# Layer 4's choice of tokens and its shared expert, in one stage instead of two

## The chip, the cores and the metric

One core of a Trainium2 chip runs the whole kernel. Its engines are TensorE (PE, matrix products, with its weight loads shown apart as PEld), VectorE (DVE), ScalarE (ACT), GpSimd (POOL) and SyncE (SP, which issues most transfers). The metric is the device time of one execution in microseconds, as the median of several runs.

## What is computed

The reference is a network of four layers on 4096 tokens of width 128. The change lies in the feed-forward part of the last one, in which each of 16 experts chooses its 512 best tokens and one shared expert sees all of them:

```python
scores = jax.nn.sigmoid(h @ gate_w.T)                    # 4096 x 16
cap = math.ceil(T / E * TOP_K)                           # 512
topk_score, topk_ids = jax.lax.top_k(scores.T, cap)
xin = h[topk_ids]
...
out = jnp.zeros_like(h).at[topk_ids.reshape(-1)].add(flat)
shared = jax.nn.silu(jnp.einsum('bsd,fd->bsf', x, sh_gate_w)) * jnp.einsum('bsd,fd->bsf', x, sh_up_w)
shared = jnp.einsum('bsf,df->bsd', shared, sh_down_w)    # hidden size 256
return out + shared
```

## The kernel before

The kernel is a row of stages. A stage is a block in which every engine has a program of its own, written out by hand; the engines meet only at semaphores, and each stage ends in a barrier of all engines. Within one engine the order of the code is the order of the work. `choice_experts` (L3240) runs the last feed-forward part in three stages.

`choice_route_stage` gets the scores of the 4096 tokens as a tile of 128 partitions by 16 experts by 32 tiles (a tile is 128 tokens) and, for each expert, the value of its last chosen score. DVE marks what is above it and what equals it, counts the first, and PE multiplies: `total` (how many are above), `within` (a causal matrix, the rank among the equals inside a tile) and `tiles` (the sum of each tile). `before_tiles` (L2889) turns these into ranks with a scan. DVE fixes which equals still fit, PE makes a second pair of products from the final mask, and a second `before_tiles` gives each chosen token its slot. Two small tiles result: `place` (slot modulo 32) and `part` (slot divided by 32), in bf16. DVE waits after each step for its own result (`link`), so the chain runs one step after the other. ACT does nothing in this stage.

`shared_and_slots_stage` does two things side by side. The shared expert runs in 16 units, 8 blocks of 512 tokens by 2 halves of the hidden size: PE makes gate and up (`project`), ACT applies silu, DVE multiplies the two (`product`, the tile `h`), PE makes four down products (`down`), and DVE copies the sum of a block out after its second half (`take`). The token lists need, for each of the 32 tiles, two comparisons on DVE (`marks`: a mask of 256 and a one-hot of 512 values a partition), two scalings on ACT (`weigh`: the tiles `values`) and 16 small products on PE (`gather`, into `tokenp`). Two tiles go with each unit. `unrolled_pipeline` writes the turns: in turn t DVE does the marks of unit t, the product of unit t-1 and the take of unit t-4; ACT does silu and then weigh of unit t; PE does project of t, gather of t-1, down of t-2. Rings of 4 (marks, values), 3 (silu, h) and 2 (gate, up) tiles limit how far one engine can run ahead: the marks of tile t wait for the gather of tile t-4 (semaphore `used`), up of unit n for the product of unit n-2. SP loads a table of numbers and the three shared weights at the stage's start, then writes the tokens and, once DVE has copied them (`score`), the scores to a table in memory. At the end DVE copies the token sums, PE spreads them and DVE writes the token list (`token`).

`chosen_experts_stage` then fetches the rows of the chosen tokens and runs the 16 experts.

In rows of the profile the digits of some names are left out (`f_score`, `f_part`), and the tiles of the two stages begin with `f3r_` and `f3t_`.

Of the kernel before, what the change touches and what calls it, by code (L numbers as in the profile page):

```python
# [6 lines left out]
F32 = mybir.dt.float32  # L7
# [2816 lines left out]
def choice_route_stage(nc, on, name, experts, capacity, score, least, combine, place, part):  # L2824

    ctx, sb, pb, sem = scope(nc)
    with ctx:
        mask, equal, rank, order = (sb(f"{name}_{w}", [P, experts, TILES]) for w in ("mask", "equal", "rank", "order"))
        count, need = sb(f"{name}_count", [P, experts]), sb(f"{name}_need", [P, experts])
        slot, low = (sb(f"{name}_{w}", [P, experts, TILES], I32) for w in ("slot", "low"))
        total_ps = pb(f"{name}_totalp", [P, experts])
        within_ps, tiles_ps = (pb(f"{name}_{w}", [P, experts, TILES]) for w in ("withinp", "tilesp"))
        S = {w: sem(f"{name}_{w}") for w in ("chain", "rest", "final")}
        block = ctx.enter_context(nc.Block())

        @block.tensor
        def _(pe):
            pe.wait_ge(S["rest"], 3)
            nc.tensor.matmul(total_ps[:, :], on.ones[:, :], count[:, :], start=True, stop=True)
            nc.tensor.matmul(within_ps[:, :, :], on.causal[:, :], equal[:, :, :], start=True, stop=True)
            nc.tensor.matmul(tiles_ps[:, :, :], on.ones[:, :], equal[:, :, :], start=True, stop=True)\
                .then_inc(S["final"], 1)
            pe.wait_ge(S["rest"], 4)
            nc.tensor.matmul(within_ps[:, :, :], on.causal[:, :], equal[:, :, :], start=True, stop=True)
            nc.tensor.matmul(tiles_ps[:, :, :], on.ones[:, :], equal[:, :, :], start=True, stop=True)\  # L2850
                .then_inc(S["final"], 1)

        @block.vector
        def _(dve):
            done = {w: 0 for w in ("chain", "rest")}

            def link(ins, w="chain"):

                done[w] += 1
                ins.then_inc(S[w], 1)  # L2860
                dve.wait_ge(S[w], done[w])

            def wide(a):
                return a.unsqueeze(2).broadcast_to([P, experts, TILES])

            nc.vector.memset(order[:, :, :], 1.0)
            last = wide(least[:, :].bitcast(F32))
            link(nc.vector.tensor_tensor(mask[:, :, :], score[:, :, :], last, ALU.is_gt), "rest")
            link(nc.vector.tensor_tensor(equal[:, :, :], score[:, :, :], last, ALU.is_equal), "rest")
            link(nc.vector.tensor_reduce(count[:, :], mask[:, :, :], AX.X, ALU.add), "rest")  # L2870
            dve.wait_ge(S["final"], 1)

            link(nc.vector.tensor_scalar(need[:, :], total_ps[:, :], -1.0, float(capacity), ALU.mult, ALU.add))
            before_tiles(nc, link, order, rank, tiles_ps, within_ps)
            link(nc.vector.tensor_tensor(rank[:, :, :], rank[:, :, :], wide(need[:, :]), ALU.is_le))
            link(nc.vector.tensor_tensor(equal[:, :, :], equal[:, :, :], rank[:, :, :], ALU.mult))
            link(nc.vector.tensor_tensor(equal[:, :, :], mask[:, :, :], equal[:, :, :], ALU.add), "rest")
            link(nc.vector.tensor_tensor(combine[:, :, :], equal[:, :, :], score[:, :, :], ALU.mult))
            dve.wait_ge(S["final"], 2)
            before_tiles(nc, link, order, rank, tiles_ps, within_ps)  # L2880
            link(nc.vector.tensor_scalar(slot[:, :, :], rank[:, :, :], -1.0, None, ALU.add))
            link(nc.vector.tensor_scalar(low[:, :, :], slot[:, :, :], SLOT_ROWS - 1, None, ALU.bitwise_and))
            link(nc.vector.scalar_tensor_tensor(mask[:, :, :], low[:, :, :], 1.0, equal[:, :, :], ALU.add, ALU.mult))
            link(nc.vector.tensor_scalar(place[:, :, :], mask[:, :, :], -1.0, None, ALU.add))
            link(nc.vector.tensor_scalar(low[:, :, :], slot[:, :, :], 5, None, ALU.arith_shift_right))
            link(nc.vector.tensor_copy(part[:, :, :], low[:, :, :]))


def before_tiles(nc, link, order, rank, tiles_ps, within_ps):  # L2889
# [9 lines left out]
    link(nc.vector.tensor_tensor(rank[:, :, :], rank[:, :, :], within_ps[:, :, :], ALU.add))  # L2899


def shared_and_slots_stage(nc, on, name, dram, experts, slot_chunks, chunks, place, part, combine, token, table):
# [8 lines left out]
    with ctx:  # L2911
        number = sb(f"{name}_number", [P, P + 1])
# [535 lines left out]
```

## Time and profile before

| | us |
|---|---|
| median of 3 runs | 2207.02 |
| lowest and highest of them | 2199.60, 2208.49 |
| the profiled execution | 2191.64 |
| its span | 2189.9 |
| choice stage, first DVE step to last | 1861.03 to 1884.34 |
| shared stage, first DVE step to the token list | 1885.28 to 1943.20 |

Over the whole span PE is busy 1745.0 us (80%), DVE 1182.9 (54%), ACT 835.5 (38%) and POOL 494.7 (23%). The profile is one execution, so times inside it are compared with each other, and only their difference is carried over to the median. Busy shares say nothing on which engine a stage waits for; for that the timeline of the stage, the waits and the windows (busy time of each engine in a stretch, with the TensorE clock that was granted) are read.

### The profile page before, as it was taken

Reading aid. Unit: us, or ns where it says so; the run is one execution under the profiler, and the core shown is the slowest. Engines: PE = TensorE matmul, PEld = TensorE weight load, DVE = VectorE, ACT = ScalarE, POOL = GpSimd, SP = SyncE. Lnnn points to the kernel's source line nnn. Section 1 sums busy time; section 2 is a strip of 40 time slices with the busy share of each in tenths; the row PEclk is TensorE's granted clock in tenths of the full one; section 3 lists DMA queues with packets and bytes.
Section 4 is the critical chain, followed back from the end, with each engine's and each line's share of the span. In section 5 each row is a group of like instructions: output and inputs, shape, how many; then the busy total and the mean of one; then the engine's idle time right before and its main releaser. Section 6 shows DMA issues by size and latency. Waiting matters only on the chain. (4 is left out here: it accounts for less than half of the span.)

```text
span 2189.9 us, 45885 instructions
## 1 busy us (share of the span) xinstructions
PE 1745.0 (80%) x18718; PEld 1241.9 (57%) x18718; DVE 1182.9 (54%) x2644; ACT 835.5 (38%) x1485; POOL 494.7 (23%) x539
## 2 busy tenths in 40 slices
PE   4897973899997772389998999999378886679893
PEld 2675552667775662257775666666256665345552
DVE  8554458878761003446753555655576663743433
ACT  6343443355553332124443223332155654332222
POOL 0321015135652335100000000000021110027883
PEclk9899977799998987679999999999699998789997
DMA  1000001400001542100013223222100000224554
GB/s 46 5 3 13 1 5 33 117 3 13 18 14 50 152 133 71 31 1 3 3 31 100 93 95 88 95 93 92 45 1 1 2 2 1 53 87 107 123 106 108
DMA packets 109885, 111.62 MB, mean 51 GB/s; under 512 B 20088, under 2 KB 78968, under 8 KB 109688
## 3 DMA queue, kind: packets, MB, share of 16 engines
q1 hardware_dynamic: 92536, 81.46, 12.3%
q0 software_dynamic: 17152, 27.35, 5.7%
q8 instruction: 145, 2.38, 0.4%
q14 instruction: 52, 0.43, 0.1%
HBM read 89.08 MB, written 24.40 MB: 52 GB/s over the span
## 5 line engine op out<-in xcount | busy, mean ns | idle before, releaser
L2702 DVE TENSOR_TENSOR f2e_prod<-f2e_upp,f2e_silu 128x512 f32<-128x512 f32 x136 | 94.0, 691 | 159.7 <-PE f2e_upp L2624 146.8
L2665 ACT ACTIVATE f2e_silu<-f2e_gatep 128x512 f32<-128x512 f32 x136 | 81.2, 597 | 254.6 <-PE f2e_gatep L2620 254.5
L1809 DVE TENSOR_REDUCE a_tops<-a_top 128x6 f32<-128x768 f32 x128 | 122.3, 955 | 53.9 <-PE a_top L1608 53.2
L1684 ACT ACTIVATE a_probs<-a_score 128x768 f32<-128x768 f32 x128 | 103.7, 810 | 105.4 <-PE a_score L1598 105.4
L2027 POOL MEMSET a_one_of<- 128x128 f32 x1 | 0.2, 204 | 599.7 <-POOLq L69 599.7
L1745 POOL TENSOR_SCALAR_AFFINE_SELECT a_probs<-a_probs 128x512 f32<-128x512 f32 x128 | 81.3, 635 | 173.6 <-ACT a_probs L1684 173.3
L3136 POOL DMA_INDIRECT f_sums<-f3e_scaled,f3e_given x64 | 100.6, 1572 | 31.0 <-issue 17.4
L1572 PE MATMUL a_score<-a_qkT,a_kM 32*128 32x256 f32 x512 | 91.5, 433 | 20.1 <-ACT a_probs L1684 19.5
L3192 ACT ACTIVATE f3e_silu<-f3e_gatep,f3e_w_bias 128x512 f32<-128x512 f32 x64 | 44.0, 687 | 145.4 <-PE f3e_upp L3162 145.4
L1584 PE MATMUL a_top<-a_kM,a_qkT 32*128 32x256 f32 x512 | 97.4, 458 | 2.0 <-DVE a_kM L1831 2.0
L993 DVE TENSOR_REDUCE a2a_tops<-a2a_top 128x6 f32<-128x768 f32 x64 | 61.4, 959 | 67.6 <-PE a2a_top L838 52.9
L2634 PEld LDWEIGHTS f2e_downp<-f_down,f2e_h 128*128 128x128 f32 x576 | 75.4, 191 | 34.2 <-issue 33.3
L3125 POOL DMA_INDIRECT f3e_xg<-f_table,f3e_taken x64 | 61.9, 966 | 126.3 <-DVE f3e_taken L3206 106.0
L2713 DVE TENSOR_TENSOR f2e_h<-f2e_prod,f2e_weight 128x512 f32<-128x512 f32 x128 | 87.2, 682 | 3.0 <-DMA f2e_weight<-f_rows 3.0
L2425 PE MATMUL f1e_hiddenp<-f1e_xT,f1e_w 128*128 128x256 f32 x192 | 55.8, 442 | 39.9 <-DMA f1e_w<-f_rows,f_w_row 34.7
L2477 DVE TENSOR_TENSOR f1e_y<-f1e_downp,f1e_w 128x256 f32<-128x256 f32 x24 | 10.2, 425 | 141.2 <-PE f1e_downp L2435 141.2
L2634 PEld LDWEIGHTS f2e_downp<-v_sb,f2e_h 128*128 128x128 f32 x512 | 67.1, 191 | 32.9 <-issue 28.2
L3218 DVE SCALAR_TENSOR_TENSOR f3e_h<-f3e_upp,f3e_w_bias,f3e_silu 128x512 f32<-128x512 f32 x64 | 48.1, 751 | 63.7 <-ACT f3e_silu L3192 63.7
L929 ACT ACTIVATE a2a_probs<-a2a_score 128x768 f32<-128x768 f32 x64 | 51.9, 811 | 80.0 <-PE a2a_score L828 80.0
L2036 POOL TENSOR_TENSOR a_sqk<-a_tk,a_wk 128x1024 f32<-128x1024 f32 x16 | 37.7, 2357 | 194.2 <-ACT a_tk L2300 194.2
L3170 PE MATMUL f3e_downp<-f3e_w_down,f3e_h 128*128 128x128 f32 x512 | 61.4, 278 | 19.4 <-DVE f3e_h L3218 19.4
L2634 PE MATMUL f2e_downp<-f_down,f2e_h 128*128 128x128 f32 x576 | 75.8, 275 | 0.5 <-DVE f2e_h L2713 0.5
(524 smaller groups left out, 4863.7 us busy)
## 6 DMA issues: line engine op xcount, KB each, us to landing
f2e_weight<-f_rows SPq DMA_DIRECT2D x256, 128.0 KB, 2.9
f_rows<-in_f_w SPq DMA_DIRECT2D x2, 2048.0 KB
f3e_w_gate<-in_f_gate SPq DMA_DIRECT2D x16, 256.0 KB, 2.7
f3e_w_up<-in_f_up SPq DMA_DIRECT2D x16, 256.0 KB, 3.2
f3e_w_down<-in_f_down SPq DMA_DIRECT2D x16, 256.0 KB, 3.4
f1e_x<-f_sorted_x SPq DMA_DIRECT2D x24, 128.0 KB, 2.3
f_sorted_y<-f1e_y SPq DMA_DIRECT2D x24, 128.0 KB, 2.0
x_sb<-in_x SPq DMA_DIRECT2D x8, 256.0 KB, 5.1
```

Of the source, the lines that this page charges most:

```text
L993: nc.vector.tensor_reduce(tops[:, :, lo:lo + 2].rearrange("p a c -> p c a"), banks.rearrange("p c (a k) -> p c a k", k=P), AX.X, ALU.max)\
L1572: nc.tensor.matmul(blocks(i)[:, 0:3:2, :], k[r, 0:P], q[r, :], start=True, stop=True)
L1584: nc.tensor.matmul(top_ps[:, c, 0:SEQ], qt[r, P:SEQ], kt[r, :], start=True, stop=True)
L1684: nc.scalar.activation(out, score_ps[:, :, 0:CW].rearrange("p c (a q) -> p c a q", q=P), ACT.Exp, scale=softmax_scale).then_inc(S["exp"], 1)
L1745: nc.gpsimd.affine_select(out=diagonal, in_=diagonal, compare_op=ALU.is_ge, fill=0.0, base=0, pattern=[[0, 4], [1, P]], channel_multiplier ...
L1809: nc.vector.tensor_reduce(tops[:, :, lo:lo + 2].rearrange("p a c -> p c a"), banks.rearrange("p c (a k) -> p c a k", k=P), AX.X, ALU.max)\
L2634: ins = nc.tensor.matmul(down_ps[i % 2][:, t, :], h[n % 3][:, t * P:(t + 1) * P], w_sb["down"][q], start=(q == 0 and t == 0), stop=(q == U ...
L2665: nc.scalar.activation(silu[n % 3][:, :], gate_ps[n % 2][:, :], ACT.Silu).then_inc(S["silu"], 1)
L2702: nc.vector.tensor_tensor(prod[n % 2][:, :], up_ps[n % 2][:, :], silu[n % 3][:, :], ALU.mult)\
L2713: nc.vector.tensor_tensor(h[n % 3][:, :], prod[n % 2][:, :], weight[m % 4][:, :], ALU.mult)\
L3125: nc.gpsimd.indirect_dma_start(out=xg[k][:, c, :], out_offset=None, in_=table, in_offset=bass.IndirectOffsetOnAxis(ap=taken[k][:, c:c + 1] ...
L3136: nc.gpsimd.indirect_dma_start(out=sums, out_offset=bass.IndirectOffsetOnAxis(ap=given[k][:, c:c + 1], axis=0), in_=scaled[k][:, c, :], in ...
```

## The change

`choice_route_stage` is gone. Its steps stand in `shared_and_slots_stage`, which now gets the scores and the last chosen values and makes `place` and `part` itself.

- DVE runs the chain of the choice with the products of units 0 to 6 and the takes of the first two blocks written in between. The copy of the scores is gone: the step that masks the scores writes them in the other order at once. Then come, for units 7 to 15, the marks of three tiles, the product of the same unit and the take of unit n-2, and behind them the marks of the last five tiles.
- ACT runs weigh of unit n and then silu of unit n; before it was silu and then weigh. Units 0 to 6 have no tiles.
- PE makes the first three products of the choice, project of units 0 to 2, the second pair of the choice, and then its turns as before (project of n, gather of n-1, down of n-2). At the end it is down of 14, gather of 15, down of 15, gather of the last five tiles.
- The token sums and their spreading use the PSUM tiles of `within` and `tiles`, and `total` uses a corner of the second down tile.
- The transfers on SP are the same, in the same order.

```diff
-    PER_UNIT = TILES // UNITS
+    FIRST, PER_UNIT = 7, 3
...
+        token_ps = within_ps[:, 0:GROUPS, :].rearrange("p g (v c) -> p g v c", v=2)
...
+        total_ps = down_ps[1][:, 0, 0:experts]
...
+        MARKS = [range(0)] * FIRST + [range(n * PER_UNIT, (n + 1) * PER_UNIT) for n in range(UNITS - FIRST)]
+        MARKS.append(range((UNITS - FIRST) * PER_UNIT, TILES))
...
-            unrolled_pipeline([(marks, 0), (product, 1), (take, 4)], UNITS)
...
+            before_tiles(nc, link, order, rank, tiles_ps, within_ps)
+            product(0, 0)
+            link(nc.vector.tensor_tensor(rank[:, :, :], rank[:, :, :], wide(need[:, :]), ALU.is_le))
+            link(nc.vector.tensor_tensor(equal[:, :, :], equal[:, :, :], rank[:, :, :], ALU.mult))
+            product(1, 1)
+            link(nc.vector.tensor_tensor(equal[:, :, :], mask_of[:, :, :], equal[:, :, :], ALU.add), "rest")
+            nc.vector.tensor_tensor(score[:, :, :], equal[:, :, :].rearrange("p e t -> p t e"),
+                                    score_of[:, :, :].rearrange("p e t -> p t e"), ALU.mult).then_inc(S["score"], 1)
+            product(2, 0)
+            dve.wait_ge(C["final"], 2)
+            before_tiles(nc, link, order, rank, tiles_ps, within_ps)
+            product(3, 1)
...
+            product(6, 0)
+            take(3, 1)
+            EARLY = 7
+            for n in range(EARLY, UNITS):
+                for t in MARKS[n]:
+                    marks(t)
+                product(n, n % 2)
+                take(n - 2, n % 2)
+            for t in MARKS[UNITS]:
+                marks(t)
+            take(UNITS - 1, 1)
...
-            unrolled_pipeline([(silus, 0), (weigh, 0)], UNITS)
+            for n in range(UNITS):
+                weigh(n, n % 2)
+                silus(n, n % 2)
+            weigh(UNITS, 0)
...
-            unrolled_pipeline([(project, 0), (gather, 1), (down, 2)], UNITS)
+            for n in range(UNITS):
+                project(n, n % 2)
+                if n >= 1:
+                    gather(n - 1, 0)
+                if n == 2:
+                    counts(1)
+                if n >= 2:
+                    down(n - 2, 0)
+            for n in range(UNITS - 2, UNITS):
+                down(n, 0)
+                gather(n + 1, 0)
```

On PE, the choice's products and the first units stood like this before, with two stage ends (the branches) between them:

```order
L2844 MATMUL f3r_totalp<-f3r_count,ones 128x16
L2845 MATMUL f3r_withinp<-f3r_equal,causal 128x512
L2846 MATMUL f3r_tilesp<-f3r_equal,ones 128x512
L2849 MATMUL f3r_withinp<-f3r_equal,causal 128x512
L2850 MATMUL f3r_tilesp<-f3r_equal,ones 128x512
L2832 UNCONDITIONAL_BRANCH
L3015 UNCONDITIONAL_BRANCH
L3024 MATMUL f3t_gatep0<-xnT_sb,f3t_w_gate 128x512
L3028 MATMUL f3t_upp0<-xnT_sb,f3t_w_up 128x512
L3024 MATMUL f3t_gatep1<-xnT_sb,f3t_w_gate 128x512
L3028 MATMUL f3t_upp1<-xnT_sb,f3t_w_up 128x512
L3036 MATMUL f3t_tokenp<-f3t_values0,f3t_onehot0 32x32 x16
```

The second pair stands right behind the first, and no projection before the second branch.

In the changed kernel, from the first pair on, one stage holds them all:

```order
L3016 MATMUL f3t_withinp<-f3t_equal,causal 128x512
L3017 MATMUL f3t_tilesp<-f3t_equal,ones 128x512
L3028 MATMUL f3t_gatep0<-xnT_sb,f3t_w_gate 128x512
L3032 MATMUL f3t_upp0<-xnT_sb,f3t_w_up 128x512
L3028 MATMUL f3t_gatep1<-xnT_sb,f3t_w_gate 128x512
L3032 MATMUL f3t_upp1<-xnT_sb,f3t_w_up 128x512
L3028 MATMUL f3t_gatep0<-xnT_sb,f3t_w_gate 128x512
L3032 MATMUL f3t_upp0<-xnT_sb,f3t_w_up 128x512
L3016 MATMUL f3t_withinp<-f3t_equal,causal 128x512
L3017 MATMUL f3t_tilesp<-f3t_equal,ones 128x512
L3053 MATMUL f3t_downp0<-f3t_w_down,f3t_h0 128x128 x4
L3028 MATMUL f3t_gatep1<-xnT_sb,f3t_w_gate 128x512
```

The projections of units 0 to 2 moved ahead of the second pair, the last of which (up of unit 2) waits for DVE's product of unit 0.

On ACT, a unit in the steady part of the shared stage began with silu and went on with the scalings of two tiles:

```order
L3000 ACTIVATE f3t_silu0<-f3t_gatep1 128x512
L3009 ACTIVATE f3t_values2<-f3t_mask2 128x16x16
L3010 ACTIVATE f3t_values2<-f3t_mask2,f3t_number 128x16x16
L3009 ACTIVATE f3t_values3<-f3t_mask3 128x16x16
L3010 ACTIVATE f3t_values3<-f3t_mask3,f3t_number 128x16x16
L3000 ACTIVATE f3t_silu1<-f3t_gatep0 128x512
```

In the changed kernel the three pairs of unit 7 (and of every unit behind it) come first and its silu last:

```order
L3001 ACTIVATE f3t_values0<-f3t_mask0 128x16x16
L3002 ACTIVATE f3t_values0<-f3t_mask0,f3t_number 128x16x16
L3001 ACTIVATE f3t_values1<-f3t_mask1 128x16x16
L3002 ACTIVATE f3t_values1<-f3t_mask1,f3t_number 128x16x16
L3001 ACTIVATE f3t_values2<-f3t_mask2 128x16x16
L3002 ACTIVATE f3t_values2<-f3t_mask2,f3t_number 128x16x16
L2992 ACTIVATE f3t_silu1<-f3t_gatep1 128x512
L3001 ACTIVATE f3t_values3<-f3t_mask3 128x16x16
```

Silu moved from the front of its unit to the end, behind the scalings that wait for the marks of the same unit.

On DVE, the steady part before had the marks of one unit and then the product of the unit ahead of it:

```order
L2959 TENSOR_TENSOR f3t_mask2<-f3_part,f3t_number_bf 128x256
L2963 TENSOR_TENSOR f3t_onehot2<-f3_place,f3t_number_bf 128x512
L2959 TENSOR_TENSOR f3t_mask3<-f3_part,f3t_number_bf 128x256
L2963 TENSOR_TENSOR f3t_onehot3<-f3_place,f3t_number_bf 128x512
L2973 TENSOR_TENSOR f3t_h1<-f3t_upp0,f3t_silu1 128x512
```

In the changed kernel, at unit 7, six comparisons are followed by the product of the same unit and by the take of unit 5:

```order
L2909 TENSOR_TENSOR f3t_mask0<-f3t_part,f3t_number_bf 128x256
L2913 TENSOR_TENSOR f3t_onehot0<-f3t_place,f3t_number_bf 128x512
L2909 TENSOR_TENSOR f3t_mask1<-f3t_part,f3t_number_bf 128x256
L2913 TENSOR_TENSOR f3t_onehot1<-f3t_place,f3t_number_bf 128x512
L2909 TENSOR_TENSOR f3t_mask2<-f3t_part,f3t_number_bf 128x256
L2913 TENSOR_TENSOR f3t_onehot2<-f3t_place,f3t_number_bf 128x512
L2923 TENSOR_TENSOR f3t_h1<-f3t_upp1,f3t_silu1 128x512
L2930 COPY g_sb<-f3t_downp0 128x512
L2909 TENSOR_TENSOR f3t_mask3<-f3t_part,f3t_number_bf 128x256
```

The product now reads the silu of the unit whose marks stand right ahead of it.

## Rows read from the trace of the kernel before

**Rows 1.** The timeline, DVE, choice stage: start, length (us), engine, line, operation, [idle <-releaser].

```profile
1867.88 0.17 DVE L2873 TENSOR_SCALAR f3r_need<-f3r_totalp 128x16 f32<-128x16 f32 x1 [4.38 <-PE f3r_tilesp L2846]
...
1871.67 0.69 DVE L2875 TENSOR_TENSOR f3r_rank<-f3r_rank,f3r_need 128x512 f32<-128x512 f32 x1
...
1883.91 0.43 DVE L2886 CAST f_part<-f3r_low 128x512 bf16<-128x512 int32 x1
```

**Rows 2.** The timeline, PE, the second pair of products in the choice.

```profile
1873.87 2.07 PE L2849 MATMUL f3r_withinp<-f3r_equal,causal 128*128 128x512 f32 x2 [6.10 <-DVE f3r_equal L2877]
...
1875.73 1.91 PE L2850 MATMUL f3r_tilesp<-f3r_equal,ones 128*128 128x512 f32 x2
```

**Rows 3.** Windows: stretch, length, busy time (x instructions) of each engine, clock, DMA share, GB/s.

```profile
745.00:768.00 23.00, 16.29 (x86) 14.33 (x85) 1.27 (x3) 6.26 (x16) 7.08 (x8) 0.80 0.51 144
1600.00:1612.00 12.00, 8.03 (x119) 5.51 (x115) 8.80 (x22) 8.05 (x20) 2.24 (x2) 1.00 0.00 0
1861.00:1885.00 24.00, 7.99 (x10) 2.78 (x10) 14.90 (x25) 0.00 (x0) 0.00 (x0) 0.58 0.00 0
1900.00:1937.00 37.00, 37.00 (x496) 22.11 (x496) 33.40 (x65) 23.16 (x59) 0.00 (x0) 1.00 0.01 2
```

**Rows 4.** The timeline, the first work of the shared stage, DVE and PE.

```profile
1885.28 0.60 DVE L2950 COPY f3t_score<-f_combine 128x512 f32<-128x512 f32 x1 [0.94 <-PEq L69]
...
1887.08 0.18 DVE L2952 CAST f3t_number_bf<-f3t_number 128x32 bf16<-128x32 f32 x1 [1.20 <-DMA f3t_number<-in_f_number]
...
1888.97 2.08 PE L3024 MATMUL f3t_gatep<-xnT_sb,f3t_w_gate 128*128 128x512 f32 x2 [11.32 <-DMA f3t_w_down<-in_f_shared_down]
```

**Rows 5.** The timeline, PE, one unit of the shared stage and the next gate.

```profile
1904.03 1.02 PE L3024 MATMUL f3t_gatep<-xnT_sb,f3t_w_gate 128*128 128x512 f32 x2
...
1904.89 1.02 PE L3028 MATMUL f3t_upp<-xnT_sb,f3t_w_up 128*128 128x512 f32 x2
...
1905.84 0.40 PE L3036 MATMUL f3t_tokenp<-f3t_values,f3t_onehot 128*32 128x32 bf16 x32
...
1906.17 1.16 PE L3047 MATMUL f3t_downp<-f3t_w_down,f3t_h 128*128 128x128 f32 x8
...
1907.17 1.02 PE L3024 MATMUL f3t_gatep<-xnT_sb,f3t_w_gate 128*128 128x512 f32 x2
```

**Rows 6.** The timeline, DVE, the last steps of the shared stage.

```profile
1941.86 0.28 DVE L2985 COPY f3t_whole<-f3t_tokenp 128x128 f32<-128x128 f32 x1
...
1942.97 0.23 DVE L2990 CAST f_token<-f3t_spreadp 128x64 uint32<-128x64 f32 x1 [0.58 <-PE f3t_spreadp L3055]
```

**Rows 7.** The timeline, DVE, one unit of the shared stage.

```profile
1903.05 0.42 DVE L2959 TENSOR_TENSOR f3t_mask<-f_part,f3t_number_bf 128x256 bf16<-128x256 bf16 x1 [0.58 <-PE f3t_tokenp L3036]
...
1904.00 0.42 DVE L2959 TENSOR_TENSOR f3t_mask<-f_part,f3t_number_bf 128x256 bf16<-128x256 bf16 x1
...
1904.93 0.68 DVE L2973 TENSOR_TENSOR f3t_h<-f3t_upp,f3t_silu 128x512 f32<-128x512 f32 x1
...
1905.53 0.68 DVE L2980 COPY g_sb<-f3t_downp 128x512 f32<-128x512 f32 x1
```

**Rows 8.** The timeline, ACT, one unit of the shared stage.

```profile
1905.09 0.60 ACT L3000 ACTIVATE f3t_silu<-f3t_gatep 128x512 f32<-128x512 f32 x1 [1.14 <-PE f3t_gatep L3024]
...
1905.58 0.41 ACT L3009 ACTIVATE f3t_values<-f3t_mask 128x256 bf16<-128x256 bf16 x1
...
1905.89 0.50 ACT L3010 ACTIVATE f3t_values<-f3t_mask,f3t_number 128x256 bf16<-128x256 bf16 x1
...
1906.29 0.41 ACT L3009 ACTIVATE f3t_values<-f3t_mask 128x256 bf16<-128x256 bf16 x1
```

**Rows 9.** DMA issues of 1850 to 1960: size, median us from issue to landing.

```profile
f_table<-f3t_score SPq DMA_DIRECT2D x1, 256.0 KB, 13.0
```

**Rows 10.** The timeline, PE, 128x128 products at the end of the attention stage.

```profile
1854.61 3.67 PE L2254 MATMUL a_tkp<-a_u,a_wvT 128*128 128x128 f32 x16 [1.12 <-ACT a_u L2306]
```

More of the change, by code:

```diff
@@ L2821 @@
 SLOT_ROWS = 32
[L2824 to L2886, printed above, removed]
@@ L2899, in before_tiles, with shared_and_slots_stage @@
     link(nc.vector.tensor_tensor(rank[:, :, :], rank[:, :, :], within_ps[:, :, :], ALU.add))
-def shared_and_slots_stage(nc, on, name, dram, experts, slot_chunks, chunks, place, part, combine, token, table):
+def shared_and_slots_stage(nc, on, name, dram, experts, slot_chunks, chunks, score_of, least, token, table):
     PARTS = slot_chunks * P // SLOT_ROWS
@@ new lines, in _, with link, wide, marks @@
+            done = {w: 0 for w in ("chain", "rest")}
+            def link(ins, w="chain"):
+                done[w] += 1
+                ins.then_inc(C[w], 1)
+                dve.wait_ge(C[w], done[w])
+            def wide(a):
+                return a.unsqueeze(2).broadcast_to([P, experts, TILES])
+            def marks(t):
+                if t >= RING:
+                    dve.wait_ge(S["used"], t - RING + 1)
+                nc.vector.tensor_tensor(mask[t % RING][:, :, :],
+                                        part[:, :, t:t + 1].broadcast_to([P, experts, PARTS]),
+                                        number_bf[:, 0:PARTS].unsqueeze(1).broadcast_to([P, experts, PARTS]),
+                                        ALU.is_equal).then_inc(S["mask"], 1)
+                nc.vector.tensor_tensor(onehot[t % RING][:, :, :],
+                                        place[:, :, t:t + 1].broadcast_to([P, experts, SLOT_ROWS]),
+                                        number_bf[:, :].unsqueeze(1).broadcast_to([P, experts, SLOT_ROWS]),
+                                        ALU.is_equal).then_inc(S["onehot"], 1)
@@ L2981, in take @@
                         .then_inc(S["taken"], 1)
-            unrolled_pipeline([(marks, 0), (product, 1), (take, 4)], UNITS)
+            nc.vector.memset(order[:, :, :], 1.0)
+            last = wide(least[:, :].bitcast(F32))
+            link(nc.vector.tensor_tensor(mask_of[:, :, :], score_of[:, :, :], last, ALU.is_gt), "rest")
+            link(nc.vector.tensor_tensor(equal[:, :, :], score_of[:, :, :], last, ALU.is_equal), "rest")
+            link(nc.vector.tensor_reduce(chosen_of[:, :], mask_of[:, :, :], AX.X, ALU.add), "rest")
@@ new lines, in _ @@
+            before_tiles(nc, link, order, rank, tiles_ps, within_ps)
+            product(3, 1)
+            link(nc.vector.tensor_scalar(slot[:, :, :], rank[:, :, :], -1.0, None, ALU.add))
+            link(nc.vector.tensor_scalar(low[:, :, :], slot[:, :, :], SLOT_ROWS - 1, None, ALU.bitwise_and))
+            product(4, 0)
+            take(1, 1)
+            link(nc.vector.scalar_tensor_tensor(mask_of[:, :, :], low[:, :, :], 1.0, equal[:, :, :], ALU.add, ALU.mult))
+            link(nc.vector.tensor_scalar(place[:, :, :], mask_of[:, :, :], -1.0, None, ALU.add))
@@ new lines, in _ @@
+            product(5, 1)
+            link(nc.vector.tensor_scalar(low[:, :, :], slot[:, :, :], 5, None, ALU.arith_shift_right))
+            link(nc.vector.tensor_copy(part[:, :, :], low[:, :, :]))
+            product(6, 0)
[8 more added lines that the diff above has]
+                marks(t)
@@ L3031, in gather @@
             def gather(n, k):
[L3032 removed]
+                for t in MARKS[n]:
                     pe.wait_ge(S["onehot"], t + 1)
@@ L3045, in down @@
                     pe.wait_ge(S["taken"], i - 1)
+                if c == 0 and i == 1:
+                    pe.wait_ge(C["need"], 1)
                 for t in range(TPB):
```

61 lines of the change are left out of this document (30 added, 31 removed).

## The prediction

> **What bounds the kernel now.** I read the timeline of the stretch that the change touches first, then the windows of the same stretch, then who waited for whom. The end of the program is no help here: the chain that ended last is the final block's, and every stage ends in a barrier, so the whole time is the sum of stage lengths, and what the change is worth is what it takes off the time from the start of the choice to the token list. Everything behind that point moves along unchanged.
>
> The choice stage is one chain on DVE. Its fifth step waits 4.38 us for three products on PE, and what follows is a row of dependent steps [rows 1]; a second pair of products costs another 3.8 us on PE before the chain can go on, from 1873.87 to 1877.64 [rows 2]. ACT has nothing to do there and PE is busy 7.99 us of 24, at a mean granted clock of 0.58, mostly its lower level of 1.2 GHz [rows 3]. The shared stage then begins: a strided copy of the scores, a wait of 1.20 us for the table of numbers, and a first product on PE at 1888.97, after an idle of 11.32 us that its weights end [rows 4]. From there on PE is the bound: it is busy 37.00 us of 37 at a clock of 1.00, DVE 33.40, ACT 23.16 [rows 3]. One unit (512 tokens by one of two halves of the hidden size) takes PE 3.14 us, from the gate product at 1904.03 to the next at 1907.17: 0.86 for gate, 0.95 for up, 0.33 for the token products of two tiles, 1.00 for down [rows 5]. Sixteen such units, then a tail of 1.34 us from the copy of the token sums (1941.86) to the end of the token list (1942.97 + 0.23 = 1943.20) [rows 6]. 1943.20 is the time to beat.
>
> **The change part by part.**
>
> *Start.* Nothing moves up to the first three products: they need the same three DVE steps, so the chain's fifth step again begins at 1867.88 [rows 1]. The table of numbers and the shared weights are now issued when the choice begins, near 1861; the wait for numbers and its conversion (1.20 and 0.18) fall into the 4.38 us in which DVE waits for PE [rows 1, 4]. Before, the weights had landed 3.7 us after the copy at 1885.28 began, so they should be there near 1865, before PE has finished its three products. The barrier between the stages, the score copy of 0.60 and the 1.20 us go away: 1888.97 less 1884.34, 4.6 us in which PE had no work, is the whole cover of that.
>
> *First products beside the chain.* The chain's prefix sums end at 1871.67 [rows 1]. PE by then has the first unit's gate and up: from 1867.7 two passes of at most 1.86 us each (1873.87 to 1875.73, at the lower clock) [rows 2]. So the first hidden product on DVE is not waited for, and costs 0.60 to 0.65 of DVE (its start to the next instruction, [rows 7]). Before, 2.20 us lay between 1871.67 and PE's second pair at 1873.87 [rows 1, 2]; with two products of 0.62 put in, the pair now starts at 1875.1. It took 3.8 us cold. Now PE has been busy since about 1863.5 (when DVE began its 4.38 us) with only a gap of some 1.5 us ahead of the pair, so I take it at the full clock: a 128x512 f32 product is 0.86 to the next and 1.02 to its end there [rows 5], 1.9 together, and the pair ends at 1877.0. The ends for this term are 1.9 and 3.8.
>
> *Rest of the chain and units 3 to 6.* Before, 1877.64 to 1884.34 (the last cast at 1883.91 and 0.43) are 6.7 us of chain [rows 1, 2]. With three products (0.62) and one take of 0.65 DVE would come to the product of unit 6 at 1877.0 + 6.7 + 1.9 + 0.65 = 1886.2. PE comes later: a down product (1.00), three whole units without token products (0.86 + 0.95 + 1.00 = 2.81 each), and the gate and up of unit 6 (0.86 + 1.02), in all 11.3 us, so 1888.3 [rows 5]. PE sets it. One more product and one take put the first mask of the token lists at 1889.6.
>
> *Units 7 to 15.* They now carry three tiles each, and the last five tiles stand behind them. PE needs 3.14 + 0.17 = 3.3 us per unit. DVE needs 0.95 per tile (mask to mask [rows 7]), 0.60 for the product and 0.65 for a take in every second unit. It would be the bound at 3.45 plus 0.33. But ACT's order was turned round as well: silu of unit n now stands behind the three pairs of scalings of unit n, where before it stood ahead of them, and the hidden product of unit n is issued directly after the marks of unit n, where before it was the unit before's. So the path runs from DVE over ACT back to DVE in each unit. With s the start of the first mask: the third mask ends at s + 1.90 + 0.42 = s + 2.32; ACT's two scalings start 0.05 and 0.31 later, silu 0.40 behind and takes 0.60 [rows 7, 8]; with 0.03 for the signal the product starts at s + 3.71, while DVE was free at s + 2.85. **DVE idles 0.86 us in each of nine units.** The unit is 3.71 + 0.60 = 4.31, and 4.96 with a take: 9 x 4.31 + 5 x 0.65 = 42.0 us. The last of these ends at 1889.6 + 42.0 = 1931.6.
>
> *Tail.* Five tiles: the last mask ends 4 x 0.95 + 0.42 = 4.2 later, ACT's scalings add 0.05 + 0.31 + 0.50, the token product 0.35: 1937.0. The last take fits beside it. With the same 1.34 us the token list is complete at 1938.4, against 1943.20. **The sum is 4.8 us less.**
>
> *The scores' table.* The write of the scores to memory now waits for DVE's product at about 1876 instead of a copy at 1885; it took 13.0 us to land [rows 9] and has over 45 us until the stage ends, as before. Nothing else waits behind it on the SP queue. The score product reads both operands strided. The strided copy took 0.60 us [rows 4], no more than straight f32 work of that size (0.69, [rows 1]), so I price it as any other.
> The Trainium skill, "Advanced Engine Details and Errata", section "SBUF Cachelines", says that accesses which each touch a new 16-byte line pay a penalty; this read steps 128 bytes from one value to the next, and the 0.60 us speaks against a penalty on DVE. Were the product doubled to 1.4 us by that rule, DVE's wait for PE at 1876.4 would hide all but a tenth.
>
> The profiled execution took 2191.64 us, its span 2189.9; the median of the three runs is 2207.02, 15.4 higher, and they spread over 8.9 us. I carry the difference over to the median: 2207.0 - 4.8 = **2202.2**.
>
> **The rivals.**
>
> *No wait in the loop.* If signals and overlaps let ACT keep up, DVE bounds the loop and 9 x 0.86 = 7.7 us more are gained; if the front is DVE-bound too, another 2.1. That is 2194.5 to 2192.4. For it: ACT has slack in total, three pairs and a silu are 2.7 us of a 4.3 us unit. Against it: the order on ACT is strict in the code, and the third mask cannot be earlier.
>
> *A cold front.* PE's clock was at its lower level through the whole choice [rows 3]. If it stays there until the second pair is done, six passes of 1.86 from 1867.7 end at 1878.9, and the pair at 1882.7 instead of 1877.0: 5.7 us later, so that the gain is gone, 2207.9. Against it: the first product of the shared stage was cold too, but PE was fed without a break behind it, and the stretch from 1900 shows 1.00. In between lies a clock that rises a few passes late: 1 to 2 us, 2203 to 2204.
>
> *The clock falls in the loop: slower than before.* PE now has work for 3.3 of 4.67 us in each unit and waits for DVE in the rest, where before it never waited. At 1.2 GHz a unit would cost PE 1.86 + 1.86 for gate and up, 1.84 for down (half of 16 products in 3.67 us [rows 10]), and 0.5 to 1.0 for three tiles, 6.1 to 6.6 us. That is 1.4 to 1.9 more than 4.67, nine times, 13 to 17 us: about 2217. It beats the gain when the unit passes 4.67 + 4.8/9 = 5.2 us, with PE cold for some six tenths of the loop. The trace has both: at a PE share of 8.03 in 12 us the clock was 1.00, at 16.29 in 23 it was 0.80 [rows 3]; the loop's share is 71%. The gaps here are short, 1.3 us, as in the first of these.
> [...]
>
> *It doesn't do what it says.* If the shared weights come late, PE's second pair stands behind projections that wait for them. 2207 at worst, since all of that lay behind the chain before. Little speaks for it, and it shares the cold front's chance.
>
> **How the numbers follow.** Forecast 0.64 (its own range 2198 to 2206); no wait in the loop 0.12 (2192 to 2196); cold front or late weights 0.17 (2203 to 2208); clock falls in the loop 0.07 (2217). The range must also carry that a median of three here can lie some 4 us to either side. From 2193 to 2209 it leaves out the slow case and an edge of the fast one. About 0.5%, 11 us, is what a measurement of this kernel can tell from no change: the forecast lies within it. Only the case without a wait passes it, and the forecast with luck: faster 0.15, within 0.79, slower 0.06.
>
> **What would show it.** In the changed profile: (1) the shared weights end no wait of PE's; the first gate product starts at 1867 to 1868, counted from the same origin. (2) The second pair starts near 1875.1 and lasts 1.9 us. (3) DVE waits for PE before the product of unit 6, and the first mask stands near 1889.6. (4) In the loop DVE's product waits some 0.86 us for ACT's silu nine times, 7 to 8 us in the waits, and units last 4.3 and 5.0. (5) PE's clock is 1.00 through the loop. (6) The token list is ready 4.8 us earlier than at 1943.20. A loop without (4), or a clock below 0.9 in (5), makes the prediction wrong.

## The result, and the profile after

| | before | changed |
|---|---|---|
| median of the first measurement, us | 2206.22 (4 runs) | 2184.76 (4 runs) |
| lowest and highest | 2199.60, 2208.49 | 2173.47, 2206.18 |
| ratio with its 95% interval | | 0.9868 [0.9832, 0.9905] |
| profiled execution, its span | 2191.64, 2189.9 | 2206.18, 2204.5 |
| mean granted clock of that execution | 0.901 | 0.891 |
| first DVE step of the choice to the token list | 82.17 | 76.27 |

The ratio leaves out the longest of the four changed runs, which is the profiled one. 2184.76 lies outside the range of 2193 to 2209, so the prediction is wrong. But the two traces differ by 5.9 us in the stretch that the change touches, not by 21, and the profiled execution of the changed kernel is 14.5 us longer than the one before, not shorter. Three later measurements of the changed kernel (36 runs, below) have a median of 2197.6.

The windows of the changed kernel (window and length, then busy us and instructions of PE, PEld, DVE, ACT and POOL, clock, DMA share, GB/s): all that lies ahead of the choice, the choice to the token list, the rest.

```profile
0.00:1882.16 1882.16, 1527.88 (x17140) 1110.05 (x17140) 1032.11 (x2319) 745.57 (x1317) 332.27 (x411) 0.89 0.14 42
1882.16:1958.43 76.27, 59.79 (x746) 35.89 (x746) 61.43 (x117) 35.72 (x81) 0.00 (x0) 0.91 0.16 38
1958.43:2204.50 246.07, 181.87 (x832) 113.81 (x832) 89.20 (x208) 56.91 (x88) 162.50 (x128) 0.90 0.52 118
```

The same three windows of the kernel before:

```profile
0.00:1861.03 1861.03, 1502.12 (x17140) 1094.02 (x17140) 1031.38 (x2319) 745.26 (x1316) 332.27 (x411) 0.90 0.14 43
1861.03:1943.20 82.17, 60.68 (x746) 34.00 (x746) 62.14 (x118) 33.29 (x81) 0.00 (x0) 0.83 0.15 36
1943.20:2189.90 246.70, 182.18 (x832) 113.89 (x832) 89.36 (x208) 56.91 (x88) 162.48 (x128) 0.91 0.52 118
```

Ahead of the choice both kernels have the same code and the same 17140 products. PE took 25.8 us more for them in the changed kernel's execution, and the choice began 21.13 us later (1882.16 against 1861.03). Behind the token list the two agree within 0.7. So the whole effect is the middle row: 76.27 for 82.17. To hold the changed trace against the prediction's times, 21.13 is taken off.

The timeline of the changed kernel, choice and first units:

```profile
1888.68 1.50 PE L3028 MATMUL f3t_gatep<-xnT_sb,f3t_w_gate 128*128 128x512 f32 x2
...
1889.01 0.17 DVE L2942 TENSOR_SCALAR f3t_need<-f3t_downp 128x16 f32<-128x16 f32 x1 [4.16 <-PE f3t_tilesp L3017]
...
1896.17 1.05 DVE L2950 TENSOR_TENSOR f3t_score<-f3t_equal,f_score 128x512 f32<-128x512 f32 x1
1896.19 1.13 PE L3016 MATMUL f3t_withinp<-f3t_equal,causal 128*128 128x512 f32 x2 [1.52 <-DVE f3t_equal L2949]
...
1897.16 1.02 PE L3017 MATMUL f3t_tilesp<-f3t_equal,ones 128*128 128x512 f32 x2
...
1898.26 0.07 DVE L2829 MEMSET f3t_order<- 128x16 f32 x1 [0.44 <-PE f3t_tilesp L3017]
...
1904.12 1.02 PE L3028 MATMUL f3t_gatep<-xnT_sb,f3t_w_gate 128*128 128x512 f32 x2
...
1904.99 1.02 PE L3032 MATMUL f3t_upp<-xnT_sb,f3t_w_up 128*128 128x512 f32 x2
...
1905.84 1.05 PE L3053 MATMUL f3t_downp<-f3t_w_down,f3t_h 128*128 128x128 f32 x8
...
1906.73 1.02 PE L3028 MATMUL f3t_gatep<-xnT_sb,f3t_w_gate 128*128 128x512 f32 x2
...
1908.82 0.69 DVE L2923 TENSOR_TENSOR f3t_h<-f3t_upp,f3t_silu 128x512 f32<-128x512 f32 x1 [1.12 <-PE f3t_upp L3032]
...
1910.03 0.41 DVE L2909 TENSOR_TENSOR f3t_mask<-f3t_part,f3t_number_bf 128x256 bf16<-128x256 bf16 x1
```

The fifth step of the chain stands at 1889.01, exactly where it was (1867.88, [rows 1]). The first gate product starts at once, the second pair takes 1.99 us (1896.19 to 1898.18) for the 3.8 of [rows 2], and DVE comes to the first mask at 1910.03.

One unit of the loop, DVE and ACT, and the end of the stage, in the same timeline:

```profile
1914.88 0.42 DVE L2909 TENSOR_TENSOR f3t_mask<-f3t_part,f3t_number_bf 128x256 bf16<-128x256 bf16 x1
...
1916.76 0.42 DVE L2909 TENSOR_TENSOR f3t_mask<-f3t_part,f3t_number_bf 128x256 bf16<-128x256 bf16 x1
...
1917.09 0.68 DVE L2913 TENSOR_TENSOR f3t_onehot<-f3t_place,f3t_number_bf 128x512 bf16<-128x512 bf16 x1
...
1917.21 0.42 ACT L3001 ACTIVATE f3t_values<-f3t_mask 128x256 bf16<-128x256 bf16 x1
...
1917.53 0.49 ACT L3002 ACTIVATE f3t_values<-f3t_mask,f3t_number 128x256 bf16<-128x256 bf16 x1
...
1917.93 0.58 ACT L2992 ACTIVATE f3t_silu<-f3t_gatep 128x512 f32<-128x512 f32 x1
...
1918.54 0.69 DVE L2923 TENSOR_TENSOR f3t_h<-f3t_upp,f3t_silu 128x512 f32<-128x512 f32 x1 [0.76 <-ACT f3t_silu L2992]
...
1919.15 0.41 DVE L2909 TENSOR_TENSOR f3t_mask<-f3t_part,f3t_number_bf 128x256 bf16<-128x256 bf16 x1
...
1951.38 0.41 DVE L2909 TENSOR_TENSOR f3t_mask<-f3t_part,f3t_number_bf 128x256 bf16<-128x256 bf16 x1
...
1958.20 0.23 DVE L2982 CAST f_token<-f3t_tilesp 128x64 uint32<-128x64 f32 x1 [0.75 <-PE f3t_tilesp L3071]
```

This is the round trip of the prediction: third mask, two scalings, silu, and only then the hidden product, 0.76 us after the end of the instruction ahead of it. The wait costs more than that: without one, the next instruction on DVE starts 0.60 us after the start of a 512-value comparison (the product that starts at 1900.02 in the run with silu first, below, behind a comparison of 1899.42), a little before the comparison's own end. So DVE could have gone on at 1917.09 + 0.60 = 1917.69 and went on at 1918.54, 0.85 us later. DVE's waits over the stage (sum, count, longest):

```profile
DVE f3t_h L2923 <- ACT f3t_silu L2992: 6.8, 9, 0.8
...
DVE f3t_need L2942 <- PE f3t_tilesp L3017: 4.2, 1, 4.2
...
DVE f3t_h L2923 <- PE f3t_upp L3032: 1.7, 3, 1.1
```

And the windows of front, loop and last five tiles, which answer to those of [rows 3]:

```profile
1882.16:1910.03 27.87, 23.82 (x80) 12.89 (x81) 20.83 (x36) 5.29 (x8) 0.00 (x0) 0.88 0.42 102
1910.03:1951.38 41.35, 32.42 (x549) 20.20 (x548) 34.50 (x70) 26.35 (x63) 0.00 (x0) 1.00 0.01 2
1951.38:1958.43 7.05, 3.55 (x119) 2.80 (x118) 6.10 (x15) 4.08 (x10) 0.00 (x0) 0.50 0.01 2
```

PE's clock is 0.88 in the front, where it was 0.58 in the choice before, and 1.00 through the loop, though PE is idle there for a fifth of the time. It falls at the loop's very end, behind three groups of token products with waits between them; the down products of unit 15 then take 1.96 us for 1.05:

```profile
1947.92 0.28 PE L3040 MATMUL f3t_withinp<-f3t_values,f3t_onehot 128*32 128x32 bf16 x16
...
1948.86 0.27 PE L3040 MATMUL f3t_withinp<-f3t_values,f3t_onehot 128*32 128x32 bf16 x16 [0.67 <-ACT f3t_values L3002]
...
1949.80 0.28 PE L3040 MATMUL f3t_withinp<-f3t_values,f3t_onehot 128*32 128x32 bf16 x16 [0.66 <-ACT f3t_values L3002]
...
1950.91 1.96 PE L3053 MATMUL f3t_downp<-f3t_w_down,f3t_h 128*128 128x128 f32 x8 [0.84 <-DVE f3t_h L2923]
```

### The profile page after: what moved, and what is told of

Its sections match the earlier page's. It is cut to its first block and busy times, and to the rows that moved or that the text cites. A ratio compares the mean times of both kernels' runs of the same rounds, so it can differ in the third digit from the quotient of the medians.

```text
span 2204.5 us, 45864 instructions
## 1 busy us (share of the span) xinstructions
PE 1769.5 (80%) x18718; PEld 1259.7 (57%) x18718; DVE 1182.7 (54%) x2643; ACT 838.2 (38%) x1485; POOL 494.8 (22%) x539
## 5 line engine op out<-in xcount | busy, mean ns | idle before, releaser
L2425 PE MATMUL f1e_hiddenp<-f1e_xT,f1e_w 128*128 128x256 f32 x192 | 64.3, 494 | 38.8 <-DMA f1e_w<-f_rows,f_w_row 33.9
```

The costliest lines, as they stand in the source:

```text
L2425: ins = nc.tensor.matmul(hidden_ps[k][b][:, c, :], w1[j % WB][:, n * P:(n + 1) * P], xT[k][:, :], start=True, stop=True)
```

## The experiments

Two questions: are 5.9 us the effect, or the 21 us of the medians; and do the steps by which I explain the 5.9 hold? The theory is that the program ahead of the choice moves the start by chance, and that the stretch alone is the effect. Its rival is that the changed kernel is faster outside the stretch in a way that one profile did not catch. In the table, "stretch" is the first DVE step of the choice to the token list in the trace of each run; the last column is (ratio - 1) x 2204 with its interval, which has to match the stretch less 82.17 by the theory. In nine of the eleven rows it does; the first and the last lie outside, both timed from few runs of the changed program (4 and 6).

| run | median | ratio [95%] | start of choice | stretch | less 82.17 | timed, us |
|---|---|---|---|---|---|---|
| first measurement | 2184.8 | 0.9868 [0.9832, 0.9905] | 1882.2 | 76.27 | -5.9 | -29 [-37, -21] |
| changed, again | 2202.8 | 0.9985 [0.9959, 1.0011] | 1872.4 | 76.3 | -5.9 | -3 [-9, 2] |
| changed, third | 2195.1 | 0.9964 [0.9944, 0.9985] | 1863.5 | 76.25 | -5.9 | -8 [-12, -3] |
| changed, fourth | 2196.7 | 0.9968 [0.9941, 0.9994] | 1859.3 | 76.26 | -5.9 | -7 [-13, -1] |
| before, again | 2204.2 | 0.9994 [0.9970, 1.0017] | 1874.2 | 82.16 | 0.0 | -1 [-7, 4] |
| silu first | 2192.2 | 0.9938 [0.9909, 0.9966] | 1869.3 | 68.61 | -13.6 | -14 [-20, -7] |
| one stage only | 2198.3 | 0.9979 [0.9953, 1.0004] | 1880.7 | 76.98 | -5.2 | -5 [-10, 1] |
| one stage, PE fed | 2196.5 | 0.9969 [0.9947, 0.9990] | 1869.7 | 76.82 | -5.4 | -7 [-12, -2] |
| before, silu last | 2215.6 | 1.0053 [1.0029, 1.0076] | 1874.0 | 91.56 | +9.4 | 12 [6, 17] |
| takes on ACT | 2185.5 | 0.9923 [0.9893, 0.9953] | 1866.8 | 65.80 | -16.4 | -17 [-24, -10] |
| takes on ACT, last one last | 2178.5 | 0.9894 [0.9873, 0.9916] | 1881.6 | 65.37 | -16.8 | -23 [-28, -19] |

**The changed kernel again, three times, and the kernel before against itself.** No edits.

> The changed kernel once more. From its first trace the stretch from the first DVE step of the choice to the token list takes 76.3 us against 82.2 before. Theory A: that stretch is all the change does, and the rest of the 21 us by which the medians differ is scatter of the attention and expert stages ahead of it, whose code is the same: the time is 5.9 us under before, ratio 0.9973, and the interval reaches 1.000 or nearly. Theory B: the change makes other stages faster too (by where the code lies or when they start): ratio about 0.987 again, 25 to 30 us under before, with stages ahead of the choice shorter than before's.

> The kernel before, unchanged, under another name, to see what two sets of runs of one program differ by. Both theories expect 1.000; theory A also expects single runs some 10 to 20 us apart, the longer ones at the lower mean clock, and stages of the profiled run that differ by several us from the first profile though nothing in them changed.

> The changed kernel a third time, for the 21 us that its first four runs lay under before and the second twelve did not. If those four were scatter, this gives 3 to 7 us under before again. If chips or sessions differ in what they make of this kernel (theory B in another form), the ratio may lie near 0.987 on another chip.

> The changed kernel once more. The stretch from the first choice step to the token list is 76.3 us, as in each trace so far. If the low first four runs were scatter of the stages ahead, the ratio lies near 0.997 (between the 0.9985 and 0.9964 of the two repeats); a ratio under 0.990 would say that something of the session or the chip decides.

The stretch is 76.25 to 76.3 in all four traces of the changed kernel and 82.16 to 82.17 in both of the kernel before. The mean of the three later ratios is 0.9972, or 6.1 us of 2204: the 5.9 of the stretch. The kernel before gives 0.9994 against itself. The third measurement ran on another chip than the other two and its ratio is no different (0.9964 against 0.9985 and 0.9968); the chip of the first one is not on record. What does move is the start of the choice, behind code that is the same in all: 1859.3 to 1882.2 over the twelve traces, 22.9 us. The fourth trace of the changed kernel:

```profile
0.00:1859.29 1859.29, 1502.99 (x17140) 1093.97 (x17140) 1030.17 (x2318) 745.52 (x1317) 332.69 (x411) 0.90 0.15 43
...
1859.29:1935.55 76.26, 59.76 (x746) 35.95 (x746) 61.42 (x117) 35.72 (x81) 0.00 (x0) 0.90 0.16 38
...
1935.55:2181.90 246.35, 181.48 (x832) 113.70 (x832) 89.32 (x209) 56.90 (x88) 162.48 (x128) 0.90 0.53 118
```

and the kernel before, again:

```profile
0.00:1874.24 1874.24, 1519.39 (x17140) 1102.92 (x17140) 1030.79 (x2318) 745.11 (x1316) 332.72 (x411) 0.89 0.15 43
1874.24:1956.40 82.16, 60.70 (x746) 33.98 (x746) 62.14 (x118) 33.30 (x81) 0.00 (x0) 0.83 0.15 36
```

The kernel before has a late start here and the changed one an early start, the reverse of the first pair of traces. PE's busy time goes with it (1519.39 against 1502.99) and DVE's doesn't. Among single executions time and mean granted clock go together: in the fourth measurement the changed kernel's runs go from 2181.87 at 0.907 to 2207.42 at 0.892. Part of the difference can be seen between 400 and 800 us, where the clock of the kernel before was 0.93 in the first trace and 0.89 again in this one. The kernel before, first trace:

```profile
400.00:800.00 400.00, 341.23 (x4988) 267.34 (x4984) 212.62 (x456) 185.92 (x325) 159.58 (x212) 0.93 0.17 50
```

The kernel before, again:

```profile
400.00:800.00 400.00, 345.01 (x4928) 265.92 (x4924) 211.71 (x452) 181.82 (x315) 156.66 (x209) 0.89 0.16 46
```

In the same 400 us the second has done 60 products fewer. Why the throttle grants one execution more than another stays open.

**Silu ahead of the scalings.** This takes away the wait of the loop alone.

```diff
             for n in range(UNITS):
-                weigh(n, n % 2)
                 silus(n, n % 2)
+                weigh(n, n % 2)
```

> The changed kernel with one part undone: on ACT silu of unit n stands ahead of the scalings of unit n again. Theory (silu behind the scalings makes DVE wait 0.76 us in each of nine units, 6.8 us): that wait is gone, DVE is the bound of units 7 to 15 at 3.45 us and 4.1 with a take, and the stretch from the first choice step to the token list takes 69.5 us instead of 76.3. Rival (PE or the ring of four mark tiles is late next): the wait shows up at another instruction of DVE and the stretch stays above 73 us.

The stretch is 68.61, 7.7 us shorter than 76.27, and the timeline of this run shows no idle time ahead of the product:

```profile
1899.08 0.42 DVE L2909 TENSOR_TENSOR f3t_mask<-f3t_part,f3t_number_bf 128x256 bf16<-128x256 bf16 x1
...
1899.42 0.68 DVE L2913 TENSOR_TENSOR f3t_onehot<-f3t_place,f3t_number_bf 128x512 bf16<-128x512 bf16 x1
...
1900.02 0.68 DVE L2923 TENSOR_TENSOR f3t_h<-f3t_upp,f3t_silu 128x512 f32<-128x512 f32 x1
```

The 7.7 are the nine waits at 0.85 us each; the 6.8 of the waits table counts each only from the end of the instruction ahead, and so did the expectation of 69.5. Units take 4.01 us with a take and 3.41 without, for 4.85 and 4.27. So the place of silu on ACT is shown as the cause of the wait. It is an order in the code and not a lack of speed: ACT is busy 26.35 of the 41.35 us of the loop.

**The kernel before with the changed orders.** The other way round: the two orders alone, in two stages.

```diff
-            unrolled_pipeline([(marks, 0), (product, 1), (take, 4)], UNITS)
+            unrolled_pipeline([(marks, 0), (product, 0), (take, 4)], UNITS)
...
-            unrolled_pipeline([(silus, 0), (weigh, 0)], UNITS)
+            unrolled_pipeline([(weigh, 0), (silus, 0)], UNITS)
```

> The kernel before with one part of the change put in alone: ACT scales the two tiles of a unit first and applies silu last, and DVE multiplies in the same turn as it marks. The theory on the wait prices a unit at 0.95 + 1.78 + 0.60 us and 0.6 for a take in every second, 3.6 in the mean, against 3.14: the stretch takes 82.2 + 16 x 0.5 = 90 us, with DVE waiting some 0.76 us for silu 16 times. Rival (PE's bound hides it, since PE was the later one before): 82 to 84 us.

```profile
DVE f3t_h L2973 <- ACT f3t_silu L3000: 11.4, 15, 0.8
...
DVE f3t_h L2973 <- PE f3t_upp L3028: 3.5, 1, 3.5
```

The waits of this kernel show the same 0.76 us, now in 15 units, and the stretch grows from 82.17 to 91.56. The round trip is a price of its own that has nothing to do with one stage or two.

**One stage only.** The choice's steps in one stage with the shared expert, but no product or take in the chain, two tiles a unit, and the second pair right behind the first on PE.

```diff
-        MARKS = [range(0)] * FIRST + [range(n * PER_UNIT, (n + 1) * PER_UNIT) for n in range(UNITS - FIRST)]
-        MARKS.append(range((UNITS - FIRST) * PER_UNIT, TILES))
+        MARKS = [range(n * 2, (n + 1) * 2) for n in range(UNITS)] + [range(0)]
...
+            unrolled_pipeline([(lambda n, k: [marks(t) for t in MARKS[n]], 0), (product, 1), (take, 4)], UNITS)
...
+            unrolled_pipeline([(silus, 0), (weigh, 0)], UNITS)
...
             counts(0)
+            counts(1)
...
+            unrolled_pipeline([(project, 0), (gather, 1), (down, 2)], UNITS)
```

> One part alone: one stage, with the transfers and the first projections early, but no product or take inside the chain, two tiles a unit and ACT's and DVE's orders as before. If the products beside the chain carry the gain, this brings only the 3.0 us between the last choice step and the first mark, and the stretch takes 79 us. If the start of the token products carries it (before, PE came to the first of them at 1894.17, 9.8 us after the chain, behind two units of projections at the low clock; here they can begin 2.2 us after the chain), it takes 82.2 - 7.7 = 74.5 us, less than the changed kernel's 76.3.

The stretch is 76.98, where I had expected 74.5. Nearly all of the change's gain, 5.2 of 5.9 us, is there with the joined stage alone. Two things in it have a number: the first mask comes 3.0 us earlier (no barrier, no score copy, no wait for the numbers), and the first token products 8.4 us earlier (24.76 us behind the first choice step for 33.14), since the weights are there and PE makes the projections of two units while DVE is in the chain. Everything else in the change (products and takes in the chain, the second pair behind three units' projections, three tiles a unit) is worth 8.4 us more together (76.98 to the 68.61 of silu first); these parts were not taken apart. Silu's place takes 7.7 of them back. The missing 2.5 us are in this kernel's timeline:

```profile
1905.48 0.30 PE L3020 MATMUL f3t_withinp<-f3t_values,f3t_onehot 128*32 128x32 bf16 x16 [4.11 <-ACT f3t_values L2984]
...
1906.59 2.08 PE L3008 MATMUL f3t_gatep<-xnT_sb,f3t_w_gate 128*128 128x512 f32 x2
...
1908.49 2.08 PE L3012 MATMUL f3t_upp<-xnT_sb,f3t_w_up 128*128 128x512 f32 x2
```

PE has made the first projections, pauses 4.11 us for the chain, and the next gate and up take 2.08 each for the 1.02 of [rows 5]. From this gate to the next, at 1912.41, it is 5.82 us for 3.14.

**The same with PE kept busy in that pause.** Four more products of 512 columns ahead of the first gather, extra work whose result nobody reads.

```diff
             def gather(n, k):
+                if n == 0:
+                    for _ in range(4):
+                        nc.tensor.matmul(down_ps[0][:, :, :].rearrange("p t d -> p (t d)"), w_sb["gate"][:, 0, :],
+                                         on.xnT[:, 0:COLS], start=True, stop=True)
```

> One stage only, as e4_one_stage_only, plus four products of 512 columns on PE whose result nobody reads, in the 4.1 us in which PE waited there for the first token tiles. If the clock that fell behind that pause (gate and up of unit 2 took 2.08 us each instead of 1.02) is what separates e4's 77.0 us from the 74.5 expected of it, those two take 1.02 again and the stretch takes 74.5 us. If they stay at 2.08, the pause was not the cause and the stretch is 77 us or more.

```profile
1890.06 3.60 PE L3018 MATMUL f3t_downp<-xnT_sb,f3t_w_gate 128*128 128x512 f32 x8
...
1894.50 0.28 PE L3024 MATMUL f3t_withinp<-f3t_values,f3t_onehot 128*32 128x32 bf16 x16 [0.85 <-ACT f3t_values L2984]
...
1895.58 1.13 PE L3008 MATMUL f3t_gatep<-xnT_sb,f3t_w_gate 128*128 128x512 f32 x2
...
1897.51 2.07 PE L3012 MATMUL f3t_upp<-xnT_sb,f3t_w_up 128*128 128x512 f32 x2 [0.81 <-DVE f3t_h L2922]
```

Gate is at the full clock now, but up behind it waits 0.81 us for DVE and takes 2.07; the unit still lasts 5.69 us, and the stretch stays at 76.82. The pause alone is not the cause. Whether the short gaps and small products that follow it are was not tried, and stays open.

**The takes moved to ACT.** If DVE bounds the loop once silu is first, then taking work off DVE must shorten it.

```diff
-                take(n - 2, n % 2)
...
-            take(UNITS - 1, 1)
...
+            def take(n):
+                if n >= 0 and n % chunks == chunks - 1:
+                    i = n // chunks
+                    act.wait_ge(S["down"], n + 1)
+                    nc.scalar.activation(on.g[:, i * TPB:(i + 1) * TPB, :].rearrange("p t d -> p (t d)"),
+                                         down_ps[i % 2][:, :, :].rearrange("p t d -> p (t d)"), ACT.Copy)\
+                        .then_inc(S["taken"], 1)
...
             for n in range(UNITS):
-                weigh(n, n % 2)
                 silus(n, n % 2)
+                weigh(n, n % 2)
+                take(n - 2)
+            take(UNITS - 1)
             weigh(UNITS, 0)
```

> Silu first as in e2_silu_first, and the eight copies of finished blocks are made by ACT instead of DVE. If DVE's work is the bound of units 7 to 15 once the wait is gone, five takes of 0.60 us leave its path there, and the stretch from the first choice step to the token list takes 65.4 us, 3.2 less than e2's 68.6; the time is 16.5 to 17 us under before. If PE (3.3 us a unit) or a new wait is the bound, the stretch stays at 67.5 or more.

The stretch falls to 65.80. Its window, beside that of silu first (68.61 us, DVE busy 60.62), shows that DVE is what got shorter:

```profile
1866.80:1932.60 65.80, 57.79 (x746) 34.93 (x746) 55.92 (x109) 38.65 (x89) 0.00 (x0) 0.93 0.19 45
```

In the loop a unit takes 3.41 us of DVE without a wait (products at 1900.65, 1904.06, 1907.47), and PE needs 3.32 (gate to gate, 1913.38 to 1916.70), so little more is to be had there from DVE alone.

DVE's last copy waits 1.2 us for the token products, since ACT makes the last take ahead of the last scalings. So the two change places:

```diff
-            take(UNITS - 1)
             weigh(UNITS, 0)
+            take(UNITS - 1)
```

> As e5_takes_on_act, with ACT's copy of the last block behind its scalings of the last five tiles instead of ahead of them. DVE waited 1.2 us there for the token sums, behind scalings that had waited for that copy: the stretch takes 65.1 us instead of 65.8, and the time is some 17 us under before, ratio 0.992.

This gives 65.37 in the trace, and the lowest ratio of all the later runs, 0.9894. It is the version to keep. Its timed gain of 23 us has an interval that just misses the 16.8 of its stretch. It was measured once, so I credit it with 16.8.

## Why the prediction was wrong

The step that failed is the one in "How the numbers follow": "The range must also carry that a median of three here can lie some 4 us to either side". I took the scatter from three runs of one kernel that spread over 8.9 us. Thirty-six later runs of the changed kernel go from 2181.9 to 2209.6, a spread of 27.7, with a standard deviation of 7.3. Their median, 2197.6, lies 4.6 below the forecast of 2202.2 and inside the range. The first four ran from 2173.5 to 2206.2. Eight us to either side instead of 4 would be nearer to that, and a range lowered by 4 more (to 2189) would still have missed 2184.8. Of the 4.6, some 3.3 are my starting value (93 later runs of the kernel before have a median of 2203.7, where I had started from the 2207.0 of three), and 1.1 are the stretch.

The runs rule out that the kernel gains 21 us as a rule. For even against this scatter the first four are low: their mean, 2187.3, is some 2.7 standard errors (7.3 / 2) below the 2197.2 of the 36. What goes with it is the granted clock. Over the 36 runs the time falls by 1.7 us for each 0.001 of the mean clock (correlation -0.96), and a straight line through them puts the clocks of the first four (0.891, 0.901, 0.905, 0.910) at 2207.2, 2190.2, 2183.4 and 2175.0 us. They took 2206.2, 2187.6, 2181.9 and 2173.5. So the four are within 2.6 us of what later runs took at the same clock, and three of them had a high one. Why they were granted it stays open.

The same step gave the chance of 0.15 for faster by over 0.5%. The first measurement says faster; the three later ones (0.15, 0.36 and 0.32% faster) say within 0.5%.

The steps of the mechanism, with 21.13 taken off the changed trace:

- *Start.* Right: the fifth step at 1867.88, the first gate product at 1867.55, and the weights end no wait of PE's.
- *First products beside the chain.* Right: the pair starts at 1875.06 (1875.1) and lasts 1.99 (1.9). The rival of a cold front is out.
- *Rest of the chain and units 3 to 6.* The bound was right, the size a little off. A unit takes PE 2.61 us (1904.12 to 1906.73) and not 2.81: down follows up after 0.85, not after the 0.95 that I had read where token products stand in between, and the next gate follows down after 0.89, not 1.00. DVE waited for PE before the products of units 4, 5 and 6 (1.7 us in three waits), not before that of unit 6 alone. The first mask came at 1888.90, 0.7 ahead of 1889.6.
- *Units 7 to 15.* Right, in kind and in size: nine waits of 0.85 us for my 0.86 (the profile's 0.76 leaves out the overlap that is lost). Unit times are 4.27 and 4.85 for my 4.31 and 4.96, and the loop takes 41.35 us for 42.0. With 0.7 from the front, the last marks start at 1930.25 and not 1931.6.
- *Tail.* 7.05 us where I had 6.8, with PE at a clock of 0.50 that I had not foreseen; it fell behind 3.1 us (1947.81 to 1950.91) in which PE was busy for 0.83. The list is ready at 1937.30 (1938.4), so the gain is 5.9 and not 4.8.
- *The scores' table.* The strided product was not priced right: 1.05 us, not 0.69. I had held the 0.60 of the strided copy [rows 4] against the 0.69 of a product, which is another operation. A copy of 128x512 f32 values that lie next to each other, from SBUF to SBUF, takes 0.42 us in the kernel before (the mean of eight, in ns in this row):

```profile
L2716 DVE COPY f2e_h<-f2e_prod 128x512 f32<-128x512 f32 x8 | 3.3, 418 | 0.0
```

So the strided copy had shown a price: 0.18 us for its one strided operand, and the product, with two, paid 0.36. DVE's wait for PE behind it covers it, as I had said for a product of 1.4; 0.44 of that wait is left.
The Trainium skill, "Advanced Engine Details and Errata", section "SBUF Cachelines", has a penalty for such reads; both the 1.05 for 0.69 and the 0.60 for 0.42 agree in kind.
- *The clock falls in the loop.* Out: 1.00 with PE busy 32.42 of 41.35 us, up to its last group of products.
The Trainium skill, "TensorE: Matmul & The Clock Gate", section "HAM oscillation — how this bites in real kernels", ties the fall of the clock to long idle gaps of PE. The slow gate and up behind the 4.11 us pause of the one-stage kernel agree with it. The slow up behind the filled pause and the fall at the loop's end do not, as the longest gaps ahead of them were 0.85 and 0.84 us; what they had in common with the first are the small token products with waits between them.

## What to carry to other kernels

Where a program runs 1.9 ms ahead of a change worth 6 us, measure the stretch that the change touches in a trace of each kernel, and check it against the timed ratio of many runs; the stretch repeated within 0.1 us here, while the time ahead of it moved by 22.9. Before giving a range, ask how far single runs of the same kernel spread, and do not read that off three; and look at the mean granted clock of each run before believing a difference of medians. When two engines answer each other inside a unit, put first on the second engine what the first will ask for next: silu behind the scalings cost 7.7 us, more than the whole change brought.

## What was unexpected of the hardware

- The same code ahead of the choice took from 1859.3 to 1882.2 us, 1.2% of the span, and the differences go with the clock that PE was granted.
- A 128x512 f32 product on DVE with both operands strided by 128 bytes took 1.05 us for 0.69 straight, and a copy with its one operand so strided 0.60 for 0.42: 0.18 us for each strided operand.
- Instructions that follow each other on DVE without a wait overlap a little, so that a wait costs more than the idle time the profile writes beside it: 0.85 us for 0.76 in the loop.
- In the last 7.05 us PE, busy for 3.55 of them, had a clock of 0.50, right behind 41 us at 1.00; no gap of PE in the loop was longer than 0.84 us.
- Four wide products in a pause of PE's kept the next gate product at 1.13 us, but not the up product behind it (2.07).
